# Graph attention: spreading a vector over the partitions with fp32 products of ones and diagonals

### Which function is being tuned?

```python
h = jnp.maximum(_layernorm(x, axis=-1), 0.0)      # x: 8192 x 64, float32
wh1 = h @ a[:D, :]                                # s, one number per row
wh2 = h @ a[D:, :]                                # t, one number per column
e = wh1 + wh2.T
e = jnp.where(e > 0, e, 0.2 * e)
scores = jnp.where(adj > 0, e, -9e15)             # adj: 8192 x 8192, int32, zeros and ones
attention = jax.nn.softmax(scores, axis=1)
return x + jax.nn.relu(attention @ h)
```

### Which lines change?

VectorE multiplies the identity with eight chunks of s at a time, which gives eight diagonals of 128x128 in float32 side by side, in two buffers. TensorE multiplies a matrix of ones with four of these diagonals at once, 512 columns; each column then holds one number of s in every partition. The parts, the turn, the pick matrix and ScalarE's two copies are gone. The diagonals lie in a stretch of the `split` buffer that was free at that time. `spread(0)` and `spread(1)` stand ahead of the sum for t, 2 and 3 behind it, 4 and 5 behind the first scaled values, 6 and 7 beside VectorE's copies of the row. The function `per_chunk` was there before.

```diff
+        s_diag = split[:].rearrange("p r k n -> p (r k n)").bitcast(F32)[:, NC * D * 3 // 2:NC * D * 2].rearrange(
+            "p (r c n) -> p r c n", r=2, n=P)
...
-            act.wait_ge(s_turned, 1)
-            act.activation(s_t[:, 0, :], s_psum[:, 0:P], ACT.Copy).then_inc(s_t_ready, 1)
-            act.activation(s_t[0:NC, 1, :], s_psum[0:NC, P:2 * P], ACT.Copy).then_inc(s_t_ready, 1)
             take_s_row(0)
...
-            pe.wait_ge(parts_ready, 3)
-            pe.transpose(s_psum[:, 0:P], s_parts[:, 0:2, :], ident_b[:])
-            pe.transpose(s_psum[0:NC, P:2 * P], s_parts[:, 2, :], ident_b[:]).then_inc(s_turned, 1)
-            pe.wait_ge(pick_ready, 1)
-            pe.wait_ge(s_t_ready, 2)
             for g in range(GROUPS):
+                pe.wait_ge(diag_ready, g + 1)
                 if g >= 2:
 
                     wait_s_row(pe, g - 1)
-                for c in range(g * GC, (g + 1) * GC):
-                    o = c % (2 * GC) * P
-
-                    pe.matmul(row_psum[:, o:o + P], pick[:, c:c + 1].to_broadcast([P, P]), s_t[:, 0, :],
-                              start=True, stop=False)
-                    ins = pe.matmul(row_psum[:, o:o + P], pick[0:NC, c:c + 1].to_broadcast([NC, P]), s_t[0:NC, 1, :],
-                                    start=False, stop=True)
+                for j in range(2):
+                    o = (g % 2) * GCOLS + j * 512
+                    ins = pe.matmul(row_psum[:, o:o + 512], ones[:],
+                                    s_diag[:, g % 2, j * GC // 2:(j + 1) * GC // 2].rearrange("p c n -> p (c n)"),
+                                    start=True, stop=True)
                 ins.then_inc(s_spread, 1)
...
-            v.tensor_copy(s_parts[:, 0], s[:]).then_inc(parts_ready, 1)
-            v.wait_ge(parts_ready, 1)
-            link(v.tensor_tensor(s_left[:], s[:], s_parts[:, 0], ALU.subtract))
-            v.tensor_copy(s_parts[:, 1], s_left[:]).then_inc(parts_ready, 1)
-            v.wait_ge(parts_ready, 2)
-            v.tensor_tensor(s_parts[:, 2], s_left[:], s_parts[:, 1], ALU.subtract).then_inc(parts_ready, 1)
+            def spread(g):
+                if g >= 2:
+
+                    v.wait_ge(s_spread, g - 1)
+                v.tensor_tensor(s_diag[:, g % 2], ident[:].unsqueeze(1).to_broadcast([P, GC, P]),
+                                per_chunk(s[:, g * GC:(g + 1) * GC], P), ALU.mult).then_inc(diag_ready, 1)
+
+            spread(0)
+            spread(1)
             v.wait_ge(prod_t_ready, 2)
             link(v.tensor_reduce(t_raw[:], prod_t[:], AX.X, ALU.add))
...
             v.tensor_scalar(t_big[:], t[:], BIG, None, ALU.mult).then_inc(t_big_ready, 1)
+            spread(2)
+            spread(3)
 
             v.wait_ge(top_ready, 1)
...
             make_big(v, 0)
+            spread(4)
+            spread(5)
...
             rest(0)
+            spread(6)
             take_s_row(5)
+            spread(7)
             take_s_row(6)
```

More of the change, by code:

```diff
@@ L79, in gat_layer @@
         h_psum = acc[:, TILES - 1, 4 * W:4 * W + D]
-        s_psum = acc[:, TILES - 1, 0:P].bitcast(BF16)
         row_psum = acc[:].rearrange("p t n -> p (t n)")
@@ L165, in gat_layer @@
         h_sum_ready = sem("h_sum_ready")
[L166 to L169, removed]
+        diag_ready = sem("diag_ready")
         s_spread = sem("s_spread")
@@ L789, in _ @@
             v.wait_ge(ident_set, 2)
-            v.tensor_tensor(pick[:], ident_b[:, 0:NC], ident_b[:, NC:2 * NC], ALU.add).then_inc(pick_ready, 1)
             for i in range(2):
```

### Where does the old version spend its time?

One profiled execution on the slowest core, in us unless ns is written; L12 is line 12 of the kernel. 1 busy time (PEld: TensorE's weight loads), 2 busy tenths in 40 slices (PEclk: granted clock), 3 DMA queues, 4 the chain that ended last, 5 costly groups with the idle time before them and its releaser, 6 DMA issues.

```text
span 783.1 us, 29517 instructions
## 1 busy us (share of the span) xinstructions
PE 730.0 (93%) x12420; PEld 713.9 (91%) x12420; DVE 701.3 (90%) x645; ACT 686.3 (88%) x1129; POOL 333.6 (43%) x386
## 2 busy tenths in 40 slices
PE   1069989999999999999999999999999999999996
PEld 1035989999999999999999999999999999999996
DVE  5977989999999998999999998999999998999897
ACT  2329968999899898989899998989898999989891
POOL 4638864333344434343333444343333444343420
PEclk9999989999999999999999999999999999999999
DMA  9900798999999999999999999999999999999990
GB/s 219 159 8 1 112 154 142 202 209 198 202 196 202 196 202 194 197 201 204 206 193 202 196 201 196 202 196 199 203 201 203 195 203 195 203 194 197 202 193 23
DMA packets 142045, 140.99 MB, mean 180 GB/s; under 512 B 4672, under 2 KB 142016, under 8 KB 142016
## 3 DMA queue, kind: packets, MB, share of 16 engines
q0 software_dynamic: 135168, 134.23, 105.5%
q1 hardware_dynamic: 6848, 6.36, 2.9%
HBM read 272.70 MB, written 2.10 MB: 351 GB/s over the span
## 4 chain that ended last, share of the span: by engine, by line
PE 91%; DVE 5%; DMA 2%; issue 1%; SPq 0%; ACT 0%; DVEq 0%
PE acc L699 59%; PE turned L687 29%; PE acc L743 2%; DMA h<-in_x 2%; PE acc L745 2%; DVE var L801 1%; DVE side L806 1%; DVE s_raw L816 1%; DVE split L872 0%; DVE split L870 0%; DVE s L818 0%; DVE s_parts L820 0%; DVE mean L795 0%; DVE h L797 0%; DVE var L902 0%
## 5 line engine op out<-in xcount | busy, mean ns | idle before, releaser
L628 ACT ACTIVATE side<-s_block,t_big 128x512 bf16<-128x512 f32 x1024 | 631.7, 710 | 0.0
L699 PE MATMUL acc<-val,split 128*128 128x130 f16 x8192 | 509.7, 220 | 0.0
L699 PEld LDWEIGHTS acc<-val,split 128*128 128x128 bf16 x8192 | 478.1, 97 | 0.0
L870 DVE TENSOR_TENSOR split<-turned,side 128x2048 bf16<-128x2048 f16 x256 | 313.0, 1223 | 47.9 <-PE turned L687 43.1
L872 DVE TENSOR_TENSOR split<-turned,split 128x2048 bf16<-128x2048 f16 x256 | 313.4, 1224 | 8.8
L687 PE MATMUL turned<-ident_b,edges 128*128 128x128 bf16 x4096 | 273.7, 221 | 19.1 <-DMA edges<-in_adj 14.2
L441 POOL DMA_DIRECT2D edges<-in_adj x256 | 191.2, 750 | 199.4 <-PE turned L687 172.5
L687 PEld LDWEIGHTS turned<-ident_b,edges 128*128 128x128 bf16 x4096 | 246.2, 114 | 19.6 <-issue 14.7
L454 POOL TENSOR_TENSOR sums<-sums,coef 128x1040 f32<-128x1040 f32 x15 | 28.9, 1924 | 94.8 <-ACT sums L646 94.8
L464 POOL TENSOR_TENSOR fill<-h_sum,lone 128x256 f32<-128x256 f32 x15 | 9.1, 608 | 105.5 <-DVE inv L891 105.5
L646 ACT ACTIVATE sums<-acc 128x260 f32<-128x260 f32 x60 | 23.3, 388 | 30.6 <-PE acc L699 27.6
(11 more groups left out here) (102 smaller groups left out, 192.5 us busy)
## 6 DMA issues: line engine op xcount, KB each, us to landing
edges<-in_adj POOLq DMA_DIRECT2D x256, 512.0 KB, 12.3
x_block<-in_x SPq DMA_DIRECT2D x16, 128.0 KB, 6.7
out<-y SPq DMA_DIRECT2D x16, 128.0 KB, 6.1
h<-in_x SPq DMA_DIRECT2D x2, 512.0 KB, 4.0
h<-in_x SPq DMA_DIRECT2D x1, 1024.0 KB, 12.3
a_b<-in_L_gnn_a SPq DMA_DIRECT2D x1, 64.0 KB, 12.7
```

The source lines that it names most:

```text
L628: ins = act.activation(side[:, r, c * ROWS:(c + 1) * ROWS], s_block[:, k], ACT.Relu, bias=t_big[:, chunk:chunk + 1], scale=BIG)
L699: ins = pe.matmul(acc[:, k, m * 2 * W:(m + 1) * 2 * W], split[:, g % SPLIT_RING, m, o:o + P], val[:, chunk, :], start=it == 0 and g == 0 a ...
L870: v.tensor_tensor(split[:, r, 1], edge, side[:, g % SIDE_RING], ALU.is_gt).then_inc(neg_done, 1)
```

### How long did it take before?

| what | value |
|---|---|
| time, median of 3 runs | 783.18 us (782.24 to 784.85) |
| profiled execution: span | 783.1 us |
| TensorE busy | 730.0 us, 93% |
| VectorE busy | 701.3 us, 90% |
| ScalarE busy | 686.3 us, 88% |
| GpSimd busy | 333.6 us, 43% |
| first product of the spread of s starts | 45.89 us |
| first turn of the first block starts | 75.46 us |

### What did the forecast say?

TensorE was taken as busy without a gap from about 110 us, so only the first block's start counted: VectorE's last copy by 77.5 us, the block about 2 us later, the rest shifting along, for 785.0 us, range 779.3 to 790.5.

### Did it help?

The edit cost 21.0% of the run time.

The kernel went from 783.86 to 951.87 us (medians of 4 runs each), a ratio of 1.2105 with a 95% interval of 1.2043 to 1.2167. That is 168 us, more than ten times what separates the ends of the predicted range, and it does not lie in the setup.

What follows compares the result with a forecast made beforehand.

Steps and rivals of the forecast that it cites:

- From about 110 us on TensorE is busy without a gap, and the change does not touch that part.: Row blocks after the setup: TensorE has no gaps from about 110 us; the change only moves the first block's start.
- The products of ones and diagonals: Setup on TensorE: 16 added fp32 products of 512 columns, 0.85 to 1.7 us each, 14 to 27 us in all.
- Diagonals delay the maximum of t and GpSimd's work by about 2 us: Setup: two diagonals on VectorE ahead of the maximum of t delay it and all GpSimd work behind it about 2 us.
- GpSimd holds up diagonals 5, 6 and 7, and the first block starts about 2 us late: Setup on VectorE: these diagonals cost some 2 to 3 us each instead of 1.2; first block about 2 us later.
- The way to the other side: Setup: GpSimd hardly holds VectorE up, last diagonal at 67, block near 71.7 us, 3.7 us earlier; faster by over 0.3%: 0.24.

### Why was the prediction wrong?

The forecast was 785.0 us, between 779.3 and 790.5; the kernel took 951.87 us. **The main cause is code loading.** The change takes 192 instructions out of TensorE's code ahead of the loop over the row blocks. The loop's 1574 instructions, unchanged themselves, then lie across eight loads of 256 instructions in place of seven, ending 12 instructions into the eighth, and at each of the 13 jumps back they are fetched again. TensorE stands still twice per jump, for 6.0 and 3.9 us at the first, 127.6 us in all, and behind each pair it runs at half clock (granted 0.50), which makes most of the other 39 us of the 167 by which the execution grew. Two runs show it from both sides: with 32 instructions that do nothing useful put ahead of the loop, the changed kernel took 785.98 us and fetched 19 packets of code instead of 136; with 64 such instructions and no part of the change the kernel before took 953.64 us and fetched 137. With 48 of them, where the loop still ends in its seventh load, it took 785.09 us.

**"From about 110 us on TensorE is busy without a gap, and the change does not touch that part."** This is the step that failed. The first half was read rightly. The second took unchanged source for unchanged execution: the loop kept its instructions but not its place. The page before had the hint, 20 packets on the instruction queue: TensorE's code ahead of, in and behind the loop is itself about 19 loads, so the loop was fetched once and then kept. The trace before shows it outright: no packet starts on that queue between 167.4 and 738.3 us, while the loop makes all of its 14 passes but the first. A change that adds or removes instructions ahead of such a loop puts that at stake, in either direction.

The Trainium skill, page "Runtime: NRT & Kernel Launch", section "Instruction fetch mechanics", states blocks of 16 KiB or 256 instructions and room for 2048 instructions on TensorE. The trace agrees on the block, 16.4 KB a packet. Eight blocks of room is an estimate from these figures. The same section states that a taken branch whose target is not in the current window of two pages has to wait until its page is fetched. The wait is there in the kernel after, 6.0 us at the first jump, but a window of two pages is not what the runs show, and they decide: the loop over seven loads of the kernel before jumped back 13 times without one packet. A loop that ended 12 instructions into its eighth load was fetched anew, nine packets at each jump (117 over 13 jumps), and one that ended four into it at 5 of 13 jumps. That the load behind the loop is asked for as well, and eight and one are more than the room, is the reading that fits, and two packets start together at each jump that stalls; it is argued and was not tried by itself.

**The products of ones and diagonals.** The estimate was 0.85 to 1.7 us for one product of 512 columns and 14 to 27 us for all sixteen. The weight loads of their passes start 0.85 us apart from 59.5 to 63.0 us, where the granted clock is 0.52, and 0.43 us apart from 53.4 to 57.0 us, where it is 1.00; a product is two passes, so it takes 1.7 or 0.86 us. All sixteen were busy 18.5 us. Right.

**Diagonals delay the maximum of t and GpSimd's work by about 2 us.** Right for the maximum, too little for the work behind it. GpSimd's maximum came at 52.22 instead of 50.02 us, though 0.8 us of that lies ahead of the change, as s itself was computed 0.8 us later in this execution (39.29 instead of 38.51). It then took 1.33 us beside VectorE's next diagonals, where it had taken 0.37, and the sum behind it started at 61.14 instead of 57.04, 4.1 us late. Diagonals 2 and 3 were done at 54.4 (forecast 54) and the scaled values at 58.3 us (forecast 58).

**GpSimd holds up diagonals 5, 6 and 7, and the first block starts about 2 us late.** Wrong for diagonal 5 and for the start. GpSimd was idle for 7.6 us behind the maximum, and as its sum came later, VectorE had diagonals 4 and 5 and the correction of the values done by 62.9 us without a wait, where 68 was forecast. Diagonals 6 and 7 took 2.97 and 1.95 us instead of 1.2, about as forecast (2 to 3). The block started at 73.9 us, 1.5 us early, and at 71.5 us, 4.0 us early, in the run of the changed kernel with 32 idle instructions ahead of the loop.

**The way to the other side, 779.5 us, promised too much.** It had GpSimd hardly hold VectorE up and the block start near 71.7 us, 3.7 us earlier, and carried that to the end. The changed kernel with 32 idle instructions ahead of the loop had that start, 71.46 us, and took 785.98 us, 0.16% longer than the kernel before (0.04 to 0.29%). The head start was lost within 60 us, since GpSimd's part of the setup did not come along. Its sum began 3 us later and took 5.60 us instead of 2.74, and VectorE's corrections of the next values took 3.46 us beside its sums instead of 2.38. Its prepared values came late, on which ScalarE, VectorE and TensorE wait in turn. The timeline of that run shows both, in order of time.

```profile
60.02 5.60 POOL L472 TENSOR_TENSOR split<-h 128x1024 f32<-128x1024 f32 x1 [7.06 <-issue]
...
73.66 3.46 DVE L848 SCALAR_TENSOR_TENSOR val<-val,big 128x1040 f16<-128x1040 f16 x2
...
80.42 1.90 PE L678 MATMUL turned<-ident_b,edges 128*128 128x128 bf16 x16 [3.37 <-DVE split L869]
...
80.51 1.10 ACT L584 ACTIVATE val<-big 128x1040 f16<-128x1040 f32 x1 [3.86 <-POOL big L224]
...
86.14 1.22 DVE L867 TENSOR_TENSOR split<-turned,side 128x2048 bf16<-128x2048 f16 x1 [3.39 <-ACT side L619]
...
88.68 1.08 PE L678 MATMUL turned<-ident_b,edges 128*128 128x128 bf16 x16 [1.21 <-DVE split L869]
...
128.12 0.39 PE L701 MATMUL acc<-h_part,ones 128*128 128x64 f32 x2
```

The last row is TensorE's first work behind the first block: at 128.12 us, where the kernel before had it at 127.28. From 4.0 us ahead it is 0.8 us behind: up to 115 us TensorE waited 9.5 us for VectorE, where the kernel before waited 3.5. The medians differ by 0.8 us too. So the setup came out slightly slower, as forecast, but by 0.8 and not 2 us, and by another way: the delay arose behind the block's start and not before it. The Trainium skill, page "SBUF — State Buffer", under "Terms", states that the port pair which VectorE and GpSimd share is locked for the whole instruction of one of them, while the other is fully blocked. By that either can be held up by the other, and the durations agree, if they contain the wait: in the kernel after VectorE's diagonal took 2.97 us instead of 1.2 and GpSimd's sum 3.92 instead of 2.74, and in the run with 32 idle instructions the sum took 5.60.

### What carries over to other kernels?

When a change adds or removes instructions ahead of a long loop, look at the instruction queue of the page before: if it moved each load once, the loop is being kept, and its place counts. A loop of 1574 TensorE instructions ran at full speed or the whole kernel 21% slower by 16 instructions of shift (785.09 and 953.64 us); after such a change compare the packets of that queue, and take any jump in them as the first suspect, ahead of the new operations. Here 32 idle instructions ahead of the loop put it back, and such instructions also make the test that tells placement from the change itself.

### What was not expected of the hardware?

- The loss has no long slope, but an edge that is not clean: 785.09, 848.57 and 953.64 us with the loop of the kernel before moved on by 48, 56 and 64 instructions, one run each. In the middle run 5 of 13 jumps back cost the whole stall and 8 nothing.
- A jump that stalls is followed by nine loads and not by the one that is missing: 117 packets over 13 jumps, and 45 over 5.
- A pair of stalls of 9.9 us on TensorE cost 13.7 us, and the 13 pairs 12.7 in the mean, since what follows them starts at a granted clock of 0.50.
